# Three of eight batch pairs of a second layer in split float16, with the splitting shared by three engines

## What was changed

For the pairs 3, 5 and 7 the hidden features are no longer multiplied in float32. GpSimd splits w2 into two float16 parts; for each of these pairs GpSimd applies scale, bias and relu to the first half of the hidden features in place (two instructions), ScalarE does so for the second half (one instruction), VectorE copies each half to float16 as its high part, and GpSimd subtracts for the low part. TensorE then makes six float16 matmuls a batch: high by high, high by low and low by high for each half. The other five pairs remain as they were.

```diff
--- before.py
+++ after.py
@@ -325,6 +325,11 @@
             return feats[:, 1 + p, 2 * i:2 * i + 2, h, j * (N // 2):(j + 1) * (N // 2)]
 
         y_full = s01[:, :, :, :].rearrange("p k t c -> p (k t c)").rearrange("p (q h n) -> p q h n", q=2, h=HT)
+        y_split = m_pow[:, 0:2].rearrange("p q h t m -> p q (h t m)").rearrange("p q (h k n) -> p q h k n", h=HT, k=2)
+        w2s = m_pow[:, 2].rearrange("p h t m -> p (h t m)")[:, 0:2 * HT * D].rearrange("p (k h d) -> p k h d", k=2, h=HT)
 
         y_fin = feats[:, 0:2].rearrange("p i b h n -> p (i b h n)").bitcast(F32).rearrange(
             "p (q j b c) -> p q j b c", q=PLACES, j=2, b=GB)
@@ -398,6 +403,13 @@
         bn_rstd = sem("bn_rstd")
         affine_ready = sem("affine_ready")
         y_full_ready = sem("y_full_ready")
+        w2_hi = sem("w2_hi")
+        w2_lo = sem("w2_lo")
+        y_scaled = sem("y_scaled")
+        y_cut0 = sem("y_cut0")
+        y_cut1 = sem("y_cut1")
+        y_part_hi = sem("y_part_hi")
+        y_part_lo = sem("y_part_lo")
         o_hi = sem("o_hi")
         o_saved = sem("o_saved")
         fin_stats = sem("fin_stats")
@@ -495,6 +507,14 @@
         EPS_OUT = EPS * (G_SCALE * X_SCALE) ** 2
         FIN_DONE = {p: max(n for n, step in enumerate(FIN_STEPS) if step[0] == p) + 1 for p in range(PAIRS)}
 
+        SPLIT_PAIRS = (3, 5, 7)
+        WHOLE_PAIRS = tuple(p for p in range(PAIRS) if p not in SPLIT_PAIRS)
+        def cut(p, h):
+            return z_all[:, h, p * 2 * N:(p + 1) * 2 * N]
         def out_place(n, b):
 
 
@@ -634,8 +654,35 @@
                 x_sums(g + 1)
             group(G - 1, False)
 
+            pool.tensor_copy(w2s[:, 0], w2t[:, :, :]).then_inc(w2_hi, 1)
+            pool.wait_ge(w2_hi, 1)
+            pool.tensor_tensor(w2s[:, 1], w2t[:, :, :], w2s[:, 0], ALU.subtract).then_inc(w2_lo, 1)
             pool.wait_ge(bn_var, 1)
             pool.tensor_tensor(bnw[:, 1, :], bnw[:, 0, :], half[:, 0:HT], ALU.pow).then_inc(bn_rstd, 1)
+            def cut_first(k, p):
+                pool.tensor_scalar(cut(p, 0), cut(p, 0), bnw[:, 4, 0:1], bnw[:, 5, 0:1], ALU.mult,
+                                   ALU.add).then_inc(y_scaled, 1)
+                pool.wait_ge(y_scaled, k + 1)
+                pool.tensor_scalar(cut(p, 0), cut(p, 0), 0.0, None, ALU.max).then_inc(y_cut0, 1)
+            def part_low(k, p, h):
+                pool.wait_ge(y_part_hi, HT * k + h + 1)
+                pool.tensor_tensor(y_split[:, k % 2, h, 1], cut(p, h), y_split[:, k % 2, h, 0],
+                                   ALU.subtract).then_inc(y_part_lo, 1)
+            pool.wait_ge(affine_ready, 1)
+            pool.wait_ge(act_read, ACT_SETUP + G * ACT_PER)
+            cut_first(0, SPLIT_PAIRS[0])
+            for k, p in enumerate(SPLIT_PAIRS):
+                if k + 1 < len(SPLIT_PAIRS):
+                    cut_first(k + 1, SPLIT_PAIRS[k + 1])
+                for h in range(HT):
+                    part_low(k, p, h)
             pool.wait_ge(bn_var, 2)
             pool.tensor_tensor(bnw[:, 1, 0:1], bnw[:, 0, 0:1], half[:, 0:1], ALU.pow).then_inc(bn_rstd, 1)
             for n, (p, (a, e)) in enumerate(FIN_STEPS):
@@ -831,13 +878,14 @@
 
 
             def relu(p, h, a, e):
-                return act.activation(y_full[:, p % 2, h, a:e], z_all[:, h, p * 2 * N + a:p * 2 * N + e], ACT.Relu,
+                return act.activation(y_full[:, WHOLE_PAIRS.index(p) % 2, h, a:e], z_all[:, h, p * 2 * N + a:p * 2 * N + e], ACT.Relu,
                                       scale=bnw[:, 4, h:h + 1], bias=bnw[:, 5, h:h + 1])
 
             def hidden(p):
 
-                if p >= 2:
-                    act.wait_ge(matmuls_done, U_OUT + 2 * (p - 2) + 2)
+                i = WHOLE_PAIRS.index(p)
+                if i >= 2:
+                    act.wait_ge(matmuls_done, U_OUT + 2 * WHOLE_PAIRS[i - 2] + 2)
                 for h in range(HT):
                     relu(p, h, 0, 2 * N).then_inc(y_full_ready, 2)
 
@@ -853,9 +901,12 @@
                 for h in range(HT):
                     relu(0, h, b * N, (b + 1) * N).then_inc(y_full_ready, 1)
             hidden(1)
-            for p in range(2, PAIRS):
+            for p in range(2, PAIRS, 2):
                 hidden(p)
+                act.activation(cut(p + 1, 1), cut(p + 1, 1), ACT.Relu, scale=bnw[:, 4, 1:2],
+                               bias=bnw[:, 5, 1:2]).then_inc(y_cut1, 1)
                 out_high(p - 2)
+                out_high(p - 1)
             out_high(PAIRS - 2)
             out_high(PAIRS - 1)
 
@@ -1355,12 +1406,24 @@
 
             dve.tensor_scalar(centred[:], ident[:], -1.0 / D, None, ALU.add)
             dve.memset(shift_rows, 0.0)
+            def part_high(k, h):
+                p = SPLIT_PAIRS[k]
+                if k >= 2:
+                    dve.wait_ge(matmuls_done, U_OUT + 2 * SPLIT_PAIRS[k - 2] + 2)
+                dve.wait_ge((y_cut0, y_cut1)[h], k + 1)
+                dve.tensor_copy(y_split[:, k % 2, h, 0], cut(p, h)).then_inc(y_part_hi, 1)
             for n in range(2):
                 out_stats(n)
+            part_high(0, 0)
             for p in range(1, PAIRS - 1):
                 for n in (2 * p, 2 * p + 1):
                     out_stats(n)
                 out_low(p - 1)
+                if p < 2 * len(SPLIT_PAIRS):
+                    part_high(p // HT, p % HT)
                 if 2 * p + 2 == EARLY:
                     dve.wait_ge(bank_read, U_OUT + EARLY)
                     early_aggregate([stats2[:, :, :]], stats2[:, EARLY - 1:EARLY])
@@ -1831,13 +1894,25 @@
                 if n % 2 == 0 and p >= PLACES:
 
                     pe.wait_ge(o_saved, p - PLACES + 1)
+                if p in SPLIT_PAIRS:
+                    q = SPLIT_PAIRS.index(p)
+                    pe.wait_ge(w2_lo, 1)
+                    for i, (part, h, k) in enumerate(((0, 0, 0), (0, 0, 1), (0, 1, 0), (0, 1, 1), (1, 0, 0), (1, 1, 0))):
+                        if n % 2 == 0 and k == 0:
+                            pe.wait_ge(y_part_lo if part else y_part_hi, q * HT + h + 1)
+                        mm = pe.matmul(banks[:, (HALF + n) % NB, :], w2s[:, k, h, :],
+                                       y_split[:, q % 2, h, part, n % 2 * N:(n % 2 + 1) * N], start=(i == 0),
+                                       stop=(i == 5))
+                    mm.then_inc(matmuls_done, 1)
+                    continue
+                i = WHOLE_PAIRS.index(p)
                 for h in range(HT):
                     if n < 2:
                         pe.wait_ge(y_full_ready, n * HT + h + 1)
                     elif n % 2 == 0:
-                        pe.wait_ge(y_full_ready, p * 2 * HT + 2 * (h + 1))
+                        pe.wait_ge(y_full_ready, i * 2 * HT + 2 * (h + 1))
                     mm = pe.matmul(banks[:, (HALF + n) % NB, :], w2t[:, h, :],
-                                   y_full[:, p % 2, h, n % 2 * N:(n % 2 + 1) * N], start=(h == 0), stop=(h == HT - 1))
+                                   y_full[:, i % 2, h, n % 2 * N:(n % 2 + 1) * N], start=(h == 0), stop=(h == HT - 1))
                 mm.then_inc(matmuls_done, 1)
 
             def residual(n):
```

## What the kernel has to compute

```python
agg = jnp.einsum('nm,bmd->bnd', A_hat, features)
x = agg.reshape(-1, d)
h = jax.nn.relu(_batchnorm(x @ W1.T + b1, g1, be1))    # 256 hidden features
out = h @ W2.T + b2                                    # 128 features
out = _batchnorm(out, g2, be2)
...
x = _layernorm(x + out)
```

## Baseline

| what | value |
|---|---|
| median of 3 executions | 416.63 us (416.15 to 433.16) |
| profiled execution, its own time | 416.07 us |
| span of the trace | 414.0 us |
| TensorE matmuls busy | 402.2 us, 97% |
| VectorE busy | 313.3 us, 76% |
| ScalarE busy | 212.7 us, 51% |
| GpSimd busy | 161.2 us, 39% |
| TensorE's share of the chain that ended last | 94% |
| mean granted TensorE clock | 0.996 |

### Its profile

How to read it: one execution, slowest core, us unless ns; L and a number is a source line. 1 busy time by engine, 2 the same in 40 slices (tenths; PEclk the granted TensorE clock), 3 DMA queues, 4 the chain that set the end, 5 groups by cost and what they waited for, 6 DMA issues and landing times.

```text
span 414.0 us, 9852 instructions
## 1 busy us (share of the span) xinstructions
PE 402.2 (97%) x3834; PEld 300.8 (73%) x3834; DVE 313.3 (76%) x805; ACT 212.7 (51%) x421; POOL 161.2 (39%) x162
## 2 busy tenths in 40 slices
PE   8999999999999999999999999999999998999991
PEld 5555559999468999964899998468999953444671
DVE  6986788999595667786777588597669767478884
ACT  6534645542892331269533033882322277896385
POOL 1008845553643622255364123544522261000374
PEclk9999999999999999999999999999999999999998
DMA  5520000003071000302500003080000005700077
GB/s 173 129 43 2 1 0 3 2 2 103 0 183 25 2 3 0 103 3 89 114 0 0 0 0 101 0 203 0 0 0 0 1 1 210 298 0 0 2 200 207
DMA packets 35913, 22.79 MB, mean 55 GB/s; under 512 B 17311, under 2 KB 34350, under 8 KB 34862
## 3 DMA queue, kind: packets, MB, share of 16 engines
q1 hardware_dynamic: 35460, 22.23, 18.5%
q10 hardware_dynamic: 426, 0.20, 0.2%
HBM read 9.84 MB, written 8.39 MB: 44 GB/s over the span
## 4 chain that ended last, share of the span: by engine, by line
PE 94%; ACT 3%; DVE 1%; POOL 0%; issue 0%; ACTq 0%
PE banks L1428 23%; PE banks L1430 22%; PE banks L1429 22%; PE banks L1839 7%; PE banks L1793 7%; PE banks L1798 3%; PE banks L1853 2%; ACT feats L867 1%; PE banks L1845 1%; ACT z_all L821 1%; PE banks L1440 1%; PE banks L1825 1%; PE banks L1476 1%; PE banks L1866 0%; PE banks L1541 0%; PE banks L1550 0%
## 5 line engine op out<-in xcount | busy, mean ns | idle before, releaser
L1428 PE MATMUL banks<-coef,feats 128*128 128x128 f16 x576 | 97.1, 219 | 0.0
L1430 PE MATMUL banks<-coef,feats 128*128 128x128 f16 x576 | 97.1, 219 | 0.0
L1429 PE MATMUL banks<-coef,feats 128*128 128x128 f16 x576 | 97.1, 219 | 0.0
L587 POOL TENSOR_TENSOR s_x<-s,s_x 128x512 f16<-128x512 f32 x24 | 31.2, 1300 | 73.4 <-ACT s_x L773 50.3
L1428 PEld LDWEIGHTS banks<-coef,feats 128*128 128x128 f16 x576 | 56.4, 98 | 0.2
L1429 PEld LDWEIGHTS banks<-coef,feats 128*128 128x128 f16 x576 | 56.4, 98 | 0.1
L1430 PEld LDWEIGHTS banks<-coef,feats 128*128 128x128 f16 x576 | 56.4, 98 | 0.0
L1132 DVE SCALAR_TENSOR_TENSOR s<-banks,s 128x512 f32<-128x512 f32 x64 | 42.1, 686 | 7.5 <-PE banks L1430 6.2
L806 ACT ACTIVATE s<-s,shift,rstd 128x128 f32<-128x128 f32 x64 | 27.8, 482 | 38.7 <-POOL shift L558 38.6
L605 POOL TENSOR_TENSOR feats<-x_all,feats 128x512 f16<-128x512 f32 x24 | 27.6, 1158 | 30.7 <-ACT feats L759 30.3
L1132 DVE SCALAR_TENSOR_TENSOR x_all<-banks,x_all 128x512 f32<-128x512 f32 x42 | 27.7, 689 | 13.4 <-PE banks L1430 12.7
(11 more groups left out here) (276 smaller groups left out, 1073.3 us busy)
## 6 DMA issues: line engine op xcount, KB each, us to landing
s<-in_x SPq DMA_DIRECT2D x16, 256.0 KB, 3.7
x_kept<-s_x SPq DMA_DIRECT2D x4, 1024.0 KB, 4.5
x_all<-x_kept SPq DMA_DIRECT2D x4, 1024.0 KB, 7.6
out<-feats SPq DMA_DIRECT2D x15, 256.0 KB, 2.8
z_all<-in_adj SPq DMA_DIRECT2D x4, 256.0 KB, 3.8
z_all<-in_L_gnn_W SPq DMA_DIRECT2D x2, 128.0 KB, 3.6
out<-feats ACTq DMA_DIRECT2D x1, 128.0 KB, 3.1
out<-feats SPq DMA_DIRECT2D x1, 128.0 KB, 3.5
```

Of the source, the lines that this page charges most:

```text
L587: pool.tensor_tensor(split_block(q, 1), blocks[q], split_block(q, 0), ALU.subtract).then_inc(b_lo, 1)
L1428: pe.matmul(dst, sta[0], mov[0], start=first, stop=False)
L1429: pe.matmul(dst, sta[0], mov[1], start=False, stop=False)
L1430: return pe.matmul(dst, sta[1], mov[0], start=False, stop=last)
```

## Timing with the edit

New time over old: 1.0533, so slower.

The changed kernel took 438.44 us (median of 6 executions, 437.57 to 439.00) against 416.15 to 416.63 us for the kernel before: 1.0533 times as long, 95% interval 1.0521 to 1.0546.

What follows compares the result with a forecast made beforehand. The second-layer stage was expected to become bound by VectorE, its last statistics moving from about 382.6 to near 385 us, with TensorE's 2.6 us lost to stalls: 2.4 us later, 418.8 us, range 415.3 to 421.5 us.

Steps and rivals of the forecast that it cites:

- slower by 2%: Second layer's 28 us stage: needs GpSimd and VectorE to hinder each other by 8 us; chance 0.04 for over 2%.
- VectorE's queue of low parts, statistics and copies: Second layer: from near 363 us, VectorE's work takes some 22 us to the last statistics, near 385 us, before about 382.6.
- two scalings of unknown price: GpSimd, second layer: two scalings added for each split pair, given no size.
- GpSimd's subtraction: GpSimd, second layer: two subtractions a split pair, about 2.3 us, twice the 512-column row.
- TensorE's waits: Second layer: about 2 us at the first split pair for GpSimd's second low part, stalls again at the others, unsized.
- VectorE's copies: Second layer: six added copies of 1,024 columns, an estimated 0.6 to 1.2 us each.
- TensorE's gain: Second layer: six float16 matmuls at 0.216 us make 1.30 us a batch; six batches give back 2.6 us.

## Review

### Why the prediction was wrong

The prediction summed the second layer alone and came to 418.8 us, at most 421.5 us; measured were 438.44 us, 22 us above the 416.4 us of the kernel before in its executions without a wait.

- **The main cause: two waits for code at the branch of the loop over the groups, 17 of the 22 us.** In the changed kernel's profile TensorE stood still twice for 6.7 to 6.8 us when it branched back, 18 instruction packets more than in the kernel before's profile were fetched (35 against 17), and the granted clock was at its lower level for some us behind each; the second layer began 18.9 us later there, and the second layer itself lost 3.4 us. By the medians of the times below, two waits cost 17 us and the change 4.9 us. With the loop 16 instructions earlier in TensorE's program, and nothing else changed but warm-up work, the changed kernel took 421.9 us with no wait. The prediction held that slower by 2% would need GpSimd and VectorE to hinder each other by 8 us inside the changed stage: this is the step that failed, as the time came from outside the stage. Its sum stood on the fast time of the kernel before and had no term for what had made one of that kernel's three executions take 433.16 us.
- **The waits aren't the change's own.** The kernel before, untouched, took 416.15 to 434.63 us in 34 executions, and 23 of them lie in the two groups that go with waits, about 425 and 433 us. The ratio of 1.0533 sets six executions of the changed kernel, which all happened to have two waits, against executions of the kernel before with none, so its size is in part the luck of the draw. At equal numbers of waits the difference is the same every time: none, 421.23 - 416.36 = 4.9 us; one, 430.23 - 425.33 = 4.9 us; two, 438.40 - 433.39 = 5.0 us (medians, of the changed kernel one execution with none and two with one); both with the loop moved, 421.94 - 417.03 = 4.9 us. So the change itself costs 4.9 us, 1.2%; of twelve executions only the one without a wait, 421.2 us, lies in the predicted range.
- **That the stage would get slower was right, its size and its engine were off.** The sum had +2.4 us, by VectorE's queue of low parts, statistics and copies; 4.9 us came, by GpSimd's. The term that was mis-sized is GpSimd's scale, bias and relu, which the prediction named as "two scalings of unknown price" and left out of the sum: they took 1.37 and 3.09 us for each split pair, 13.4 us in all. In GpSimd's queue they stand ahead of the low parts that TensorE waited for (4.6 us of waits), and 11.8 us of the stage hung on that queue alone. With them left out but for one column, the changed kernel with its loop moved took 417.6 instead of 421.9 us, 0.6 us above the kernel before with its loop moved the same way. So what VectorE, ScalarE and GpSimd's subtractions add costs 0.6 us on balance with what TensorE gains; each by itself wasn't measured.
- **TensorE's waits** were put at about 2 us at the first split pair, without a size at the others. It waited 1.0 us at the first, 1.2 and 2.1 us at the second and 0.2 us at the third: the long ones came where the scaling of pair 7 stood ahead of pair 5's low parts.
- **VectorE's copies** were put at 0.6 to 1.2 us and took 0.70 us; GpSimd's subtraction was put at 2.3 us for 1,024 columns and took 2.20 us. Those estimates from the nearest rows held.
- **TensorE's gain** of 2.6 us was priced from matmuls in a row, and in a row they kept that price: seven took 1.68 us, 0.216 us each and the last one's end. The waits of 4.6 us for GpSimd's low parts were more than this gain.

How the wait is decided in one execution is open. Shown is that moving the loop by an edit of the warm-up sets how often it comes: none in 21 executions with the loop 16 instructions earlier, one in the profiled execution with it 16 instructions later (its four times, 428.2 to 432.6 us, lie around that of one wait), and none, one or two where it was. Both edits also change the warm-up itself, and no run moved the loop and left the warm-up as it was, so that the place alone decides is not shown. That the pause is a fetch of code follows from the nine packets that go with each wait, of which two are moved in the pause and a third within 1 us of its end, while the same branch without a wait goes with none. What fills the rest of the pause isn't shown. The Trainium skill, in "Runtime: NRT & Kernel Launch", section "Instruction fetch mechanics", says that a taken branch whose target isn't in the current window of two pages "forces a DMA fetch of the target page before execution can continue", and that code comes in blocks of 16 KiB: the trace agrees on the fetch and on the block, 35 packets of 0.57 MB in all and 6.8 us of standing still at the branch. On the two pages it does not: nine blocks are fetched again for a turn after a wait, yet without a wait the loop runs its second and third turn with no block fetched, and the measurement decides. Whether the change makes the waits likelier (two in nine of twelve executions, against 15 of 34) these counts don't settle; TensorE's program ahead of the loop is unchanged, and 48 instructions more behind the loop of the kernel before brought it two waits, none, one and one.

### What to carry to other kernels

Where a kernel's times stand in groups, settle what the groups are before comparing: here a difference of 1.2% looked like 5.3% because the six executions of one kernel all had two waits for code in a loop and the other's fast ones had none. Where such waits show at a long loop, moving it by a few instructions is worth a try: eight warm-up matmuls fewer took the kernel before from a spread of 416 to 434 us to 417 us in each of ten executions, for about 0.7 us. And an instruction of unknown price at the head of a queue that another engine waits on belongs into the sum with its worst plausible price, not outside it.

### What the runs showed of the hardware

- A branch back over a loop of 76.75 us of TensorE's work cost nothing visible in the executions without instruction packets there (the next matmul started 0.21 us after the start of the last), and 6.6 to 6.8 us of standing still in those with nine packets; one and the same program did either from execution to execution.
- Around the end of such a pause the granted clock was at its lower level for several us (0.74 on average in 8 us behind it), so a pause of 6.8 us made the turn 9.5 us longer. A pause of 2.1 us in the second layer was followed by 0.57 and 0.58 in windows of 4 us in two profiles, and by 1.00 in a third.
- On GpSimd a relu in float32 (one operand, maximum with zero) of 1,024 columns took 3.09 us on average (2.78 to 3.30), more than a scale and bias of the same columns in one instruction (1.37 us; 1.20, 1.20 and 1.71) and more than a subtraction of two operands (2.20 us). The Trainium skill, in "GPSIMD Engine Reference", section "Engine selection", calls instructions with one input "roughly line-rate" there; the maximum, 2.3 times as long as the scale and bias and 1.4 times as long as the subtraction of two, doesn't agree, and the measurement decides.
